# Graph layer on one core: edge products moved two steps ahead, sums moved in front of the moments, relus in front of deviation and normalisation

## The chip, the cores and the metric

The kernel runs on one core of a Trainium2 chip. Its time is the device time of one execution in microseconds (us). Before the change three executions took 821.25, 822.94 and 825.37 us; the median is 822.94 us.

## What is computed

The inputs are 6250 nodes with 256 features, 100000 edges with 64 features each, and two weight matrices. Cut to what matters, the reference is:

```python
src = edge_index[0]
sums = segment_sum(edge_attr, src, num_segments=n)
counts = segment_sum(ones, src, num_segments=n)
edge_attr_agg = sums / maximum(counts, 1.0)[:, None]
combined = concatenate([x, edge_attr_agg, u[batch]], axis=1)      # 256 + 64 + 128 columns
h = relu(combined @ W1 + b1)                                      # 512 hidden
y = x + (h @ W2 + b2)                                             # 256 out
out = (y - mean(y)) / sqrt(var(y) + 1e-05)                        # per node
```

## The kernel before

**Stages.** The kernel first sorts the edges into rows by node (up to about 450 us), then adds the rows up with one-hot products (to about 690 us), and then runs the layers for all nodes (from 690 us to the end at 819.4 us). Everything that the change touches lies in this last stage. The product of the node features with the first 256 rows of W1, with the bias and the part of `u` in it, was made earlier and lies in `pre`.

**Steps.** The stage has 25 steps (`STEPS`); step g handles 250 nodes (two columns of 125). Five engines each run their own list of work in order, and semaphores tie them together. Of step g these are the parts, by the names of the code:

- `split_means` (VectorE, L1236 to L1244) makes a high and a low part of the edge means of two steps at once, so it runs in every second step only.
- `transpose_means` (TensorE, L912) turns the parts, `save_aggt` (ScalarE, L697) copies them to SBUF as `aggt`.
- `first_layer_edges` (TensorE, L922 and L924) multiplies them with the edge rows of W1: 8 products into one of two PSUM buffers `h_p`. The text calls them the edge products.
- `hidden_sum` (VectorE, L1231) adds `h_p` to `pre`, in two instructions. The text calls them the sums.
- `relu` (ScalarE) has three instructions: one over all 1000 columns into `h_high` (L703), then two that apply the relu to `pre` itself (L708). It waits for the sums and, since there are two buffers of h, for the second layer of two steps before.
- `low_hidden` (GpSimd, L605) takes the low part of h as `pre` less `h_high`, two instructions; `add_b2` (GpSimd, L596) adds a bias to a later step's x.
- `second_layer` (TensorE, L940): 24 products into PSUM, `y`.
- `moments` (VectorE): z = y + x (L1251), the statistics (L1256) and mean and variance `mv` (L1260). It waits for the second layer and until the stored output of two steps before has left the buffer z, of which there are two.
- `deviation` (ScalarE, L712): the square root `std`. `finish_norm` (VectorE): the reciprocal `rstd` (L1264) and `shift` (L1266). `normalize` (ScalarE, L718): two instructions on z. `store_step` (SyncE, L514): two DMAs of z to the output.

**The order of the work around the change** is written out by hand, per engine:

- TensorE, iteration g: transposes of step g+2, edge products of step g+1, second layer of step g.
- VectorE, step g: split (g even, up to g = 20), moments of g, sums of g+2, reciprocal and shift of g.
- ScalarE, step g: deviation of g, copy `aggt` of g+3, relus of g+2, normalisation of g. Its first 20 steps are a loop of two turns with ten steps each.
- GpSimd, step g: low part of h of g, then the bias of g+3. SyncE: the stores.

The edge products of one step wait until the sums of two steps before have emptied their `h_p` and until their own `aggt` is copied.

Of the kernel before, what the change touches and what calls it, by code (L numbers as in the profile page):

```python
# [113 lines left out]
STEPS = COLS // 2  # L114
# [5 lines left out]
def build(nc, x, src, attr, u, w1, b1, w2, b2, out):  # L120
# [12 lines left out]
    with ctx:  # L133
# [481 lines left out]
        def _(act):  # L615
# [78 lines left out]
            def save_aggt(g, b):  # L694
                act.wait_ge(s_aggt_p, g + (1 + PAIR))
                act.wait_ge(s_h_p, g + 1)
                nc.scalar.copy(aggt[b][:, :], aggt_p[b]).then_inc(s_aggt, 1)  # L697

            def relu(g, b):
                act.wait_ge(s_hsum, g * 2 + (2 + 4))  # L700
                act.wait_ge(s_y, g + 1)
                act.sem_inc(s_own_act, 1)
                nc.scalar.activation(h_r[b][0][:, :], pre[:, bass.ds(g * (KH * NW), KH * NW)], ACT.Relu).then_inc(s_h, 1)  # L703
                act.wait_ge(s_h, g + 1)
                act.sem_inc(s_own_act, 1)
                for c in range(2):
                    half = pre[:, bass.ds(g * (KH * NW) + c * (KH * NP), KH * NP)]
                    nc.scalar.activation(half, half, ACT.Relu).then_inc(s_relu, 1)  # L708

            def deviation(g, b):  # L710
                act.wait_ge(s_mv, g * 2 + 2)
                nc.scalar.activation(std[0:NP, b, :], mv[0:NP, b, :, 1], ACT.Sqrt,  # L712
                                     bias=eps_col[0:NP, :]).then_inc(s_std, 1)

            def normalize(g, b):
                act.wait_ge(s_shift, g + 1)
                for c in range(2):
                    nc.scalar.activation(z[b][0:NP, c * DIM:(c + 1) * DIM], z[b][0:NP, c * DIM:(c + 1) * DIM],  # L718
                                         ACT.Identity, scale=rstd[0:NP, b, c:c + 1],
                                         bias=shift[0:NP, b, c:c + 1]).then_inc(s_out, 1)  # L720

            def step(g, b, left=STEPS):
                deviation(g, b)
                if left > 3:
                    save_aggt(g + 3, 1 - b)
                if left > 2:
                    relu(g + 2, b)
                normalize(g, b)

            save_aggt(0, 0)  # L730
# [4 lines left out]
            with act.Fori(0, PAIRS) as m:  # L735
                for s in range(PAIR):
                    step(m * PAIR + s, s % 2)
# [4 lines left out]
        def _(pe):  # L742
# [163 lines left out]
            def transpose_means(g, b):  # L906
                if g >= 2:
                    pe.wait_ge(s_aggt, g - 1)
                pe.wait_ge(s_mean_lo, g // 2 + 1)
                for c in range(2):  # L910
                    both = mean_parts[g // 2 % 2][0:NP, g % 2 * 2 + c, :, :].rearrange("p s f -> p (s f)")
                    last = nc.tensor.transpose(aggt_p[b][:, c * NP:(c + 1) * NP], both.bitcast(F32), ident[0:NP, 0:NP])  # L912
                last.then_inc(s_aggt_p, 1)

            def first_layer_edges(g, b):
                pe.wait_ge(s_aggt, g + 1)
                if g == 1:
                    pe.wait_ge(s_agg, 6)
                pe.wait_ge(s_hsum, g * 2 + 2)
                for k in range(KH):  # L920
                    at = k // 2 * 512 + k % 2 * NW
                    nc.tensor.matmul(h_p[b][:, at:at + NW], w1er[0][:, k * P:(k + 1) * P], aggt[b][:, :],  # L922
                                     start=True, stop=False)
                    last = nc.tensor.matmul(h_p[b][:, at:at + NW], w1er[1][:, k * P:(k + 1) * P], aggt[b][:, :],  # L924
                                            start=False, stop=True)
                last.then_inc(s_h_p, 1)

            def second_layer(g, b):
                if g == 0:
                    pe.wait_ge(s_agg, BANKS)  # L930
                pe.wait_ge(s_h, g + 1)
                pe.wait_ge(s_z, g * 2 + 2)
                for c in range(2):
                    for part in range(2):
                        if part == 1:
                            pe.wait_ge(s_h_lo, g * 2 + (c + 1 + 4))
                        for k in range(KH):
                            at = (c * KH + k) * NP
                            for w_part in range(2 - part):
                                last = nc.tensor.matmul(y_p[b][0:NP, c * DIM:(c + 1) * DIM],  # L940
                                                        h_r[b][part][:, at:at + NP],
                                                        w2r[w_part][:, k * DIM:(k + 1) * DIM],
                                                        start=(part == k == w_part == 0), stop=(part == 1 and k == KH - 1))
                last.then_inc(s_y, 1)

            transpose_means(0, 0)
            transpose_means(1, 1)
            first_layer_edges(0, 0)
            for g in range(STEPS):
                if g + 2 < STEPS:  # L950
                    transpose_means(g + 2, g % 2)
                if g + 1 < STEPS:
                    first_layer_edges(g + 1, 1 - g % 2)
                second_layer(g, g % 2)

        @block.vector
        def _(dve):
# [269 lines left out]
            def hidden_sum(g, b):  # L1227
                dve.wait_ge(s_h_p, g + 3)
                both = pre[:, bass.ds(g * (2 * KH * NP), 2 * KH * NP)].rearrange("p (c k n) -> p k c n", c=2, n=NP)
                for r in range(2):  # L1230
                    nc.vector.tensor_tensor(  # L1231
                        both[:, 2 * r:2 * r + 2, :, :],
                        h_p[b][:, r * 512:r * 512 + 2 * NW].rearrange("p (k c n) -> p k c n", k=2, c=2),
                        both[:, 2 * r:2 * r + 2, :, :], ALU.add).then_inc(s_hsum, 1)

            def split_means(q):  # L1236
                b, n = q % 2, min(4, COLS - q * 4)
                if q >= 2:
                    dve.wait_ge(s_aggt_p, 2 * q - 2 + PAIR)
                whole = means[0:NP, q * 4 * FEAT:(q * 4 + n) * FEAT].rearrange("p (c f) -> p c f", f=FEAT)  # L1240
                high, low = mean_parts[b][0:NP, 0:n, 0, :], mean_parts[b][0:NP, 0:n, 1, :]
                nc.vector.tensor_copy(high, whole).then_inc(s_mean_hi, 1)
                dve.wait_ge(s_mean_hi, q + 1)
                nc.vector.tensor_tensor(low, whole, high.bitcast(F32), ALU.subtract).then_inc(s_mean_lo, 1)  # L1244

            def moments(g, b, before):
                dve.wait_ge(s_xb, g * 2 + 2)
                dve.wait_ge(s_y, g + 3)
                dve.wait_ge(s_store[b], before * 16 + 32)
                for c in range(2):  # L1250
                    nc.vector.tensor_tensor(z[b][0:NP, c * DIM:(c + 1) * DIM], y_p[b][0:NP, c * DIM:(c + 1) * DIM],  # L1251
                                            xs[0:NP, bass.ds(g * (2 * DIM) + c * DIM, DIM)],
                                            ALU.add).then_inc(s_z, 1)
                dve.wait_ge(s_z, g * 2 + (2 + 4))
                for c in range(2):
                    nc.vector.bn_stats(stats[0:NP, b, c, :], z[b][0:NP, c * DIM:(c + 1) * DIM]).then_inc(s_stats, 1)  # L1256
                dve.wait_ge(s_stats, g * 2 + 2)
                dve.sem_inc(s_own_dve, 1)
                for c in range(2):
                    nc.vector.bn_aggr(mv[0:NP, b, c, :], stats[0:NP, b, c, :]).then_inc(s_mv, 1)  # L1260

            def finish_norm(g, b):
                dve.wait_ge(s_std, g + 1)
                nc.vector.reciprocal(rstd[0:NP, b, :], std[0:NP, b, :]).then_inc(s_rstd, 1)  # L1264
                dve.wait_ge(s_rstd, g + 1)
                nc.vector.scalar_tensor_tensor(shift[0:NP, b, :], mv[0:NP, b, :, 0], -1.0, rstd[0:NP, b, :],  # L1266
                                               ALU.mult, ALU.mult).then_inc(s_shift, 1)

            def step(g):
                if g % 2 == 0 and 2 * (g // 2 + 2) < STEPS:  # L1270
                    split_means(g // 2 + 2)
                moments(g, g % 2, g // 2 * 2)
                if g + 2 < STEPS:
                    hidden_sum(g + 2, g % 2)
                finish_norm(g, g % 2)

            for k in (6, 7, 0, 1):
# [32 lines left out]
```

## Time and profile before

The profiled execution took 821.18 us, 1.76 us under the median of the three runs. Its span, from the first to the last instruction, is 819.4 us; the other 1.8 us lie around it.

| what | before |
| --- | --- |
| median of the runs | 822.94 us |
| profiled execution, its span | 821.18 us, 819.4 us |
| TensorE, VectorE busy | 741.4 us (90%), 721.8 us (88%) |
| ScalarE, GpSimd busy | 490.2 us (60%), 413.0 us (50%) |
| granted TensorE clock, mean | 0.987 |
| start of the last stage's sums of counts | 689.64 us |
| first relu of the steps loop (step 2's, L703) | 706.92 us |
| last relu (step 24's, L703) | 806.78 us |

PE is TensorE, DVE VectorE, ACT ScalarE, POOL GpSimd, SP SyncE. PE and PEld in the rows by stretches are TensorE's products and weight loads. A group's row has the busy us, the mean ns of one and the idle us before. A row of the timeline has the start, the length, the engine, the line, the operation, the tiles it writes and reads with their shapes, and how many instructions were merged into it; in brackets stand idle time before it and what ended that. The busy shares over the whole span say little on the last stage, where the five engines work in another balance than before.

### The profile page before, as it was taken

To read this page: it belongs to the slowest core of one execution; us is meant where nothing else is said; L and a number is where in the kernel's file an instruction comes from. 1 tells how busy PE (TensorE), PEld (TensorE's weight loads), DVE (VectorE), ACT (ScalarE), POOL (GpSimd) and SP (SyncE) were. 2 spreads that over 40 slices of the span, in tenths; PEclk is the share of its full clock that TensorE was granted. 3 is DMA by queue.
4 is the path that set the end of the run, shared out by engine and by line. 5 is a ranking of instruction groups with operands and counts; after the bars stand their busy time and mean duration, and the time that the engine had idled before them with its cause. 6 is when DMAs were issued, how large, how long until landed. Compare 5 with 4: busy or idle time off the path is not lost.

```text
span 819.4 us, 32086 instructions
## 1 busy us (share of the span) xinstructions
PE 741.4 (90%) x11366; PEld 712.9 (87%) x11367; DVE 721.8 (88%) x2349; ACT 490.2 (60%) x998; POOL 413.0 (50%) x410
## 2 busy tenths in 40 slices
PE   5798999999999999999999878989887987999995
PEld 3597988899999999999999778989887987888994
DVE  8899999999999999999995498989898987889885
ACT  1254665666666666666667545555554553788875
POOL 4065666677777777777777120000010000788883
PEclk9999999999999999999999999999999999999999
DMA  6365675666765666666654789999997770012122
GB/s 209 112 211 183 194 191 165 212 200 199 206 232 206 205 208 223 215 206 202 221 201 157 250 267 283 285 287 285 284 289 226 231 245 21 27 51 64 51 63 65
DMA packets 75279, 156.31 MB, mean 191 GB/s; under 512 B 11476, under 2 KB 51669, under 8 KB 75114
## 3 DMA queue, kind: packets, MB, share of 16 engines
q1 hardware_dynamic: 58346, 102.33, 42.0%
q0 software_dynamic: 16896, 53.54, 18.2%
q8 instruction: 16, 0.26, 0.1%
q14 instruction: 21, 0.17, 0.1%
HBM read 95.47 MB, written 60.37 MB: 190 GB/s over the span
## 4 chain that ended last, share of the span: by engine, by line
PE 46%; DVE 34%; issue 7%; DMA 6%; ACT 5%; SPq 1%; ACTq 0%; POOL 0%; DVEq 0%; POOLq 0%
PE ps L823 26%; DVE onehot L1192 18%; PE ps L759 8%; PE ps L886 5%; DVE perm L1097 5%; DMA out<-z 2%; DVE pre L1231 2%; ACT h_high L703 2%; ACT z L718 1%; DVE attr_buf L1012 1%; DVE attr_buf L1006 1%; DMA where_d<-where 1%; ACT pre L708 1%; DVE z L1251 1%; DVE stats L1256 1%
## 5 line engine op out<-in xcount | busy, mean ns | idle before, releaser
L576 POOL DMA_INDIRECT sorted_rows<-payload,idx x264 | 299.9, 1136 | 145.1 <-ACT payload L626 65.7
L823 PE MATMUL ps<-attr_buf,perm 128*128 128x198 bf16 x3168 | 306.6, 254 | 1.2 <-ACT attr_buf L619 1.2
L626 ACT CAST payload<-ps 128x792 bf16<-128x792 f32 x264 | 213.4, 834 | 146.9 <-PE ps L823 143.2
L823 PEld LDWEIGHTS ps<-attr_buf,perm 128*128 128x128 bf16 x3168 | 291.8, 97 | 6.9 <-issue 1.5
L1097 DVE TENSOR_SCALAR perm<-place_of,pos 128x512 bf16<-128x512 int16 x792 | 246.7, 370 | 7.9 <-PE ps L823 4.2
L1192 DVE TENSOR_SCALAR onehot<-node_of,sup 128x256 bf16<-128x256 int16 x903 | 197.1, 290 | 45.0 <-PE ps L886 25.5
L886 PE MATMUL ps<-sup,onehot 128*128 128x64 bf16 (+1 forms) x6192 | 194.5, 193 | 32.1 <-DVE onehot L1192 27.1
L886 PEld LDWEIGHTS ps<-sup,onehot 128*128 128x128 bf16 x6192 | 192.0, 97 | 34.8 <-issue 34.8
L684 ACT ACTIVATE apart<-node_of,sup 128x256 bf16<-128x256 int16 x129 | 65.6, 508 | 101.6 <-PE ps L886 99.8
L605 POOL TENSOR_TENSOR h_low<-pre,h_high 128x500 fp32r<-128x500 f32 x50 | 62.3, 1267 | 100.7 <-ACT pre L708 100.4
L596 POOL TENSOR_TENSOR xs<-xs,b_all 125x256 f32<-125x256 f32 x50 | 38.1, 783 | 132.9 <-DMA xs<-in_x 132.9
L759 PE MATMUL ps<-xt,w1x 128*128 128x125 f32 x800 | 100.1, 279 | 0.7 <-ACT xt L631 0.7
L759 PEld LDWEIGHTS ps<-xt,w1x 128*128 128x128 f32 x800 | 95.2, 195 | 1.5 <-ACT xt L631 1.1
L1006 DVE TENSOR_TENSOR attr_buf<-attr_buf 128x576 f32<-128x576 f32 x88 | 65.9, 750 | 7.9 <-DMA attr_buf<-in_edge_attr 7.8
L637 ACT ACTIVATE pre<-ps,hid_bias 128x125 f32 (+1 forms) x200 | 56.9, 375 | 19.2 <-PE ps L759 19.2
L1012 DVE TENSOR_TENSOR attr_buf<-attr_buf 128x576 f32<-128x576 f32 x88 | 65.4, 744 | 0.0
L687 ACT ACTIVATE onehot<-apart 128x256 bf16<-128x256 bf16 x129 | 53.8, 417 | 4.1
L940 PE MATMUL ps<-w_high,h_high 128*125 128x256 f32 x200 | 50.3, 284 | 1.2 <-ACT h_high L703 0.8
L940 PE MATMUL ps<-w_low,h_high 128*125 128x256 f32 x200 | 49.6, 280 | 0.0
L940 PE MATMUL ps<-w_high,h_low 128*125 128x256 f32 x200 | 34.2, 292 | 8.6 <-POOL h_low L605 8.5
L940 PEld LDWEIGHTS ps<-w_high,h_high 128*125 128x125 f32 x200 | 37.2, 186 | 1.8 <-ACT h_high L703 1.0
L940 PEld LDWEIGHTS ps<-w_high,h_low 128*125 128x125 f32 x200 | 26.7, 185 | 12.4 <-POOL h_low L605 11.9
(147 smaller groups left out, 600.4 us busy)
## 6 DMA issues: line engine op xcount, KB each, us to landing
sup<-sorted_rows SPq DMA_DIRECT2D x129, 396.0 KB, 4.1
attr_buf<-in_edge_attr SPq DMA_DIRECT2D x43, 576.0 KB
xs<-in_x SPq DMA_DIRECT2D x10, 560.0 KB
out<-z SPq DMA_DIRECT2D x25, 224.0 KB
x_stage<-in_x SPq DMA_DIRECT2D x47, 112.0 KB
sorted_rows<-payload,idx POOLq DMA_INDIRECT x264
pre<-jump_d SPq DMA_DIRECT2D x1, 1560.0 KB, 10.5
pre<-first_d SPq DMA_DIRECT2D x1, 780.0 KB, 7.3
```

What stands on the lines that cost most here:

```text
L576: pool.indirect_dma_start(out=sorted_rows, out_offset=bass.IndirectOffsetOnAxis(ap=idx[:, n:n + 1], axis=0), in_=payload[s][:, :], in_offs ...
L605: nc.gpsimd.tensor_tensor(h_r[b][1][:, at:end], pre[:, g * KH * NW + at:g * KH * NW + end], h_r[b][0][:, at:end].bitcast(F32), ALU.subtrac ...
L626: nc.scalar.copy(payload[s][:, :].rearrange("p (r w) -> p r w", w=PART), slots_p[s % PSUM_BUFS]).then_inc(s_pay, 1)
L684: nc.scalar.activation(apart[k // 2 % 2][:, :], node_of[:, :], ACT.Abs, scale=-1.0, bias=place_in[k][:, ACT_SLOT, :]).then_inc(s_apart, 1)
L759: last = nc.tensor.matmul(pre_p[b][:, k * NP:(k + 1) * NP], w1x[:, c, k * P:(k + 1) * P], xt[b][:, c, :], start=(c == 0), stop=(c == KX - 1))
L823: last = nc.tensor.matmul(slot_p[s % PSUM_BUFS][r].rearrange("p (h f) -> p h f", f=PLANE), places, parts(a, t * CB + s), start=(t == 0 and ...
L886: last = nc.tensor.matmul(ps[:, bass.ds(at[k] + h * 512, width)], onehot[k % HOT_BUFS][:, r, h * P:(h + 1) * P], sup[k][:, r, part * PLANE ...
L940: last = nc.tensor.matmul(y_p[b][0:NP, c * DIM:(c + 1) * DIM], h_r[b][part][:, at:at + NP], w2r[w_part][:, k * DIM:(k + 1) * DIM], start=( ...
L1006: nc.vector.tensor_tensor(left, whole, high, ALU.subtract).then_inc(s_rest, 1)
L1012: nc.vector.tensor_tensor(low, left, middle, ALU.subtract).then_inc(s_low, 1)
L1097: last = nc.vector.tensor_scalar(perm[s][:, t, :], place_of[:, :], pos[:, bass.ds(c * CT + (t * CB + s), 1)], None, ALU.is_equal)
L1192: last = nc.vector.tensor_scalar(onehot[k % HOT_BUFS][:, r, :], node_of[:, :], place_in[k][:, r, :], None, ALU.is_equal)
```

## The change

Three lists get another order; no instruction of the computation is added or dropped.

- TensorE, iteration g: transposes of g+3, edge products of g+2, second layer of g. The transposes of step 2 and the edge products of step 1 come ahead of the loop.
- VectorE, step g: split, sums of g+2, moments of g, reciprocal and shift of g.
- ScalarE, step g: copy `aggt` of g+3, relus of g+2, deviation of g, normalisation of g.

```diff
             def step(g, b, left=STEPS):
-                deviation(g, b)
                 if left > 3:
                     save_aggt(g + 3, 1 - b)
                 if left > 2:
                     relu(g + 2, b)
+                deviation(g, b)
                 normalize(g, b)
...
             first_layer_edges(0, 0)
+            transpose_means(2, 0)
+            first_layer_edges(1, 1)
             for g in range(STEPS):
+                if g + 3 < STEPS:
+                    transpose_means(g + 3, 1 - g % 2)
                 if g + 2 < STEPS:
-                    transpose_means(g + 2, g % 2)
-                if g + 1 < STEPS:
-                    first_layer_edges(g + 1, 1 - g % 2)
+                    first_layer_edges(g + 2, g % 2)
                 second_layer(g, g % 2)
...
             def step(g):
                 if g % 2 == 0 and 2 * (g // 2 + 2) < STEPS:
                     split_means(g // 2 + 2)
-                moments(g, g % 2, g // 2 * 2)
                 if g + 2 < STEPS:
                     hidden_sum(g + 2, g % 2)
+                moments(g, g % 2, g // 2 * 2)
                 finish_norm(g, g % 2)
```

VectorE's list in step 0, before (split, moments, sums, reciprocal, shift; what an instruction waits for stands in brackets, s_h_p is set by the edge products, s_y by the second layer, s_store0 by the stores, s_std by the deviation):

```order
L1242 CAST mean_parts<-means 125x4x64 [waits s_aggt_p]
L1244 TENSOR_TENSOR mean_parts<-means,mean_parts 125x4x64 [waits s_mean_hi]
L1251 TENSOR_TENSOR z<-ps,xs 125x256 [waits s_store0,s_y,s_xb]
L1256 BN_STATS stats<-z 125x6 [waits s_z]
L1260 BN_AGGR mv<-stats 125x2 [waits s_stats]
L1231 TENSOR_TENSOR pre<-ps,pre 128x2x2x125 [waits s_h_p]
L1264 RECIPROCAL rstd<-std 125x2 [waits s_std]
L1266 SCALAR_TENSOR_TENSOR shift<-mv,rstd 125x2 [waits s_rstd]
```

The same step in the change (the lines of VectorE's code are two further down):

```order
L1244 CAST mean_parts<-means 125x4x64 [waits s_aggt_p]
L1246 TENSOR_TENSOR mean_parts<-means,mean_parts 125x4x64 [waits s_mean_hi]
L1233 TENSOR_TENSOR pre<-ps,pre 128x2x2x125 [waits s_h_p]
L1253 TENSOR_TENSOR z<-ps,xs 125x256 [waits s_store0,s_y,s_xb]
L1258 BN_STATS stats<-z 125x6 [waits s_z]
L1262 BN_AGGR mv<-stats 125x2 [waits s_stats]
L1266 RECIPROCAL rstd<-std 125x2 [waits s_std]
L1268 SCALAR_TENSOR_TENSOR shift<-mv,rstd 125x2 [waits s_rstd]
```

The sums stood between the statistics and the reciprocal, and now stand ahead of z. Each of the rows of z, BN_STATS, BN_AGGR and the sums is the first of two instructions, and the second, without a wait, is left out.

ScalarE's list at the head of the loop, before (s_mv is set by mv, s_hsum by the sums):

```order
L712 ACT_TABLE_LOAD
L712 ACTIVATE std<-mv,eps_col 125x2 [waits s_mv]
L695 REGISTER_ALU
L696 REGISTER_ALU [waits s_aggt_p]
L697 CAST aggt<-ps 128x250 [waits s_h_p]
L700 ISA
L701 REGISTER_ALU [waits s_hsum]
L703 ISA [waits s_y]
L703 ACTIVATE h_high<-pre 128x1000
L708 ACTIVATE pre<-pre 128x500 [waits s_h]
```

The same place in the change:

```order
L696 REGISTER_ALU [waits s_aggt_p]
L697 ACT_TABLE_LOAD
L697 CAST aggt<-ps 128x250 [waits s_h_p]
L700 ISA
L701 REGISTER_ALU [waits s_hsum]
L703 ISA [waits s_y]
L703 ACTIVATE h_high<-pre 128x1000
L708 ACTIVATE pre<-pre 128x500 [waits s_h]
L711 ISA
L712 ACT_TABLE_LOAD
L712 ACTIVATE std<-mv,eps_col 125x2 [waits s_mv]
```

The square root went behind the relus, and the loop's body holds two loads of ScalarE's function table in place of one; both stand in the first of the ten steps of a turn.

## Rows read from the trace of the kernel before

**Rows 1.** 800 to 810 us: busy us by engine, then clock, DMA share, GB/s.
```profile
800.00:810.00 10.00, 7.72 (x60) 7.01 (x59) 6.67 (x21) 8.13 (x16) 6.05 (x6) 1.00 0.17 54
```

**Rows 2.** The chain that ended last, 717 to 727 us: start, us, what.
```profile
717.05 0.77 DVE z L1251 x2
...
718.99 1.16 DVE pre L1231 x2
...
720.35 1.05 ACT h_high L703
...
724.02 1.91 DMA out<-z
...
726.05 0.77 DVE z L1251 x2
```

**Rows 3.** Timeline of ScalarE, 749 to 757 us.
```profile
749.53 1.08 ACT L718 ACTIVATE z<-z,shift,rstd 125x256 f32<-125x256 f32 x2
750.63 1.28 ACT L712 ACT_TABLE_LOAD   x1
751.92 0.29 ACT L712 ACTIVATE std<-mv,eps_col 125x2 f32<-125x2 f32 x1
...
752.57 1.04 ACT L703 ACTIVATE h_high<-pre 128x1000 fp32r x1
753.73 1.13 ACT L708 ACTIVATE pre<-pre  x2
754.77 1.08 ACT L718 ACTIVATE z<-z,shift,rstd 125x256 f32<-125x256 f32 x2
755.75 0.28 ACT L712 ACTIVATE std<-mv,eps_col 125x2 f32<-125x2 f32 x1
755.94 0.35 ACT L697 CAST aggt<-ps 128x250 fp32r<-128x250 f32 x1
756.33 1.05 ACT L703 ACTIVATE h_high<-pre 128x1000 fp32r x1
```

**Rows 4.** Timeline of VectorE, 754.8 to 758 us.
```profile
754.88 1.23 DVE L1231 TENSOR_TENSOR pre<-ps,pre 128x500 f32<-128x500 f32 x2
756.07 0.17 DVE L1264 RECIPROCAL rstd<-std 125x2 f32<-125x2 f32 x1
756.26 0.65 DVE L1266 SCALAR_TENSOR_TENSOR shift<-mv,rstd 125x2 f32<-125x2 f32 x1
756.84 0.28 DVE L1242 CAST mean_parts<-means 125x256 fp32r<-125x256 f32 x1
757.16 0.85 DVE L1244 TENSOR_TENSOR mean_parts<-means,mean_parts 125x256 fp32r<-125x256 f32 x1
```

**Rows 5.** Timeline of GpSimd at the same time.
```profile
754.43 2.47 POOL L605 TENSOR_TENSOR h_low<-pre,h_high 128x500 fp32r<-128x500 f32 x2 [1.34 <-ACT pre L708]
```

**Rows 6.** Timeline of all engines in the last step, 814.9 to 815.7 us.
```profile
814.90 0.30 ACT L712 ACTIVATE std<-mv,eps_col 125x2 f32<-125x2 f32 x1 [2.65 <-DVE mv L1260]
815.22 0.17 DVE L1264 RECIPROCAL rstd<-std 125x2 f32<-125x2 f32 x1 [0.36 <-ACT std L712]
815.42 0.16 DVE L1266 SCALAR_TENSOR_TENSOR shift<-mv,rstd 125x2 f32<-125x2 f32 x1
815.62 0.60 ACT L718 ACTIVATE z<-z,shift,rstd 125x256 f32<-125x256 f32 x1 [0.43 <-DVE shift L1266]
```

**Rows 7.** Groups by shape, VectorE, 700 to 800 us: the full casts of the split.
```profile
L1242 DVE CAST mean_parts<-means 125x256 fp32r<-125x256 f32 x10 | 5.7, 575 | 0.0
```

**Rows 8.** First and last relu of the steps loop, timeline of ScalarE.
```profile
706.92 1.04 ACT L703 ACTIVATE h_high<-pre 128x1000 fp32r x1 [0.83 <-DVE pre L1231]
...
806.78 1.04 ACT L703 ACTIVATE h_high<-pre 128x1000 fp32r<-128x1000 f32 x1 [0.96 <-DVE pre L1231]
```

**Rows 9.** Timeline of TensorE: the first products of two iterations that follow without a wait.
```profile
748.42 0.38 PE L912 MATMUL ps<-ident,mean_parts 125*128 125x125 f32 x2
...
752.51 0.38 PE L912 MATMUL ps<-ident,mean_parts 125*128 125x125 f32 x2
```

## The prediction

> **What bounds the kernel now.** I read the chain of waits of the last stage first. In it one pattern comes back: z of a step, statistics, the sums of two steps ahead, the relus, the normalisation, the store, and then z of the step two later, which needs the same buffer. From one z to that next one it takes 726.05 - 717.05 = 9.00 us, 4.50 a step; 1.91 of it is the stored output on its way [rows 2]. Next I looked at what the engines could do if nothing waited. Two iterations of TensorE that follow each other without a wait start 752.51 - 748.42 = 4.09 us apart [rows 9]. So TensorE is not what ends a step now, though not far from it. Between the first and the last relu of the loop lie 806.78 - 706.92 = 99.86 us for 22 steps, 4.54 each [rows 8], which agrees with the chain.
>
> **What the change removes.** The sums and the relus leave the chain of the buffer z: statistics, root, reciprocal, shift, normalisation and store now follow directly. The sums with what follows them to the start of h take 720.35 - 718.99 = 1.36 us [rows 2]; with the relus' 2.2 us (below) some 3.5 of the 9.0 us go from that chain, so it no longer bounds.
>
> **What it adds: a ring between VectorE and ScalarE.** Each engine takes its list in order. ScalarE now has the relus of g+2 in front of the root of g. VectorE then waits for that root before it makes the reciprocal and the shift, and behind these, in the next step, stand the split and the sums of g+3. The relus of g+3 wait for those sums. So sums, relus, root, reciprocal, shift, (split,) next sums follow one another, step after step, and nothing in that ring can be overlapped. Before, the root stood ahead of the relus and was done while VectorE made the sums.
>
> I go round the ring once, from R, the start of a relu's h_high:
>
> - The halves of `pre` start 753.73 - 752.57 = 1.16 later, and the next instruction 754.77 - 753.73 = 1.04 after these [rows 3]: the root at R + 2.20. Mean and variance are ready earlier: z to the instruction behind them takes 718.99 - 717.05 = 1.94 [rows 2], and z starts before R, right behind the sums.
> - Reciprocal 815.22 - 814.90 = 0.32 after the root, shift 0.20 after that [rows 6]: issued at R + 2.72.
> - Here GpSimd comes in. Its low part starts 754.43 - 753.73 = 0.70 after the start of the halves [rows 3, 5], at R + 1.86, and has two instructions of 2.47 / 2 = 1.24 [rows 5], so the first ends at R + 3.10. A shift issued while GpSimd works ends when that work does: the one at 756.26 took 0.65 and ended at 756.91, the low part at 756.90 [rows 4, 5], while with GpSimd idle it took 0.16 [rows 6]. So the shift ends at R + 3.12, against R + 2.88 without that wait.
> - ScalarE: normalisation 0.04 behind the shift [rows 6], copy of `aggt` 755.75 - 754.77 = 0.98 later, next h 756.33 - 755.94 = 0.39 after that [rows 3]: R + 4.53.
> - VectorE, without a split: the next instruction starts 0.08 ahead of the shift's end (756.84 against 756.91 [rows 4]), so the sums at R + 3.04; they last 1.23 [rows 4] and h follows 0.2 behind them [rows 2]: R + 4.5. So a **short step takes 4.53 us**, ScalarE's own list by a little.
> - With a split: 0.32 for the cast and 0.77 for the subtraction (its 0.85 less the 0.08 overlap) stand ahead of the sums [rows 4]: R + 5.6. The cast is of the kind that GpSimd can hold up, too, now behind the second low part, which ends at R + 4.34; held, it would cost about 1.0 more. The mean cast of the trace is 0.575, against 0.28 for one that is not held [rows 7, 4], so some are, mostly behind shorter work than here. I take 0.4, between 0 and 1.0. So a **long step takes 6.0 us**.
>
> Of the 22 steps between the first and the last relu, the even ones from 2 to 20 have a split: 10 long, 12 short. That is 10 x 6.0 + 12 x 4.53 = 114.4 us in place of 99.86: **+14.5**.
>
> TensorE's part of the change costs nothing inside the loop: its 4.09 us [rows 9] lie under the ring's step of 5.2 on average, and the edge products of g+2 wait for a copy made just ahead of R, so that the second layer ends near R + 4.1, before the next h in either kind of step. GpSimd's list (2.47 for the low part [rows 5] and the bias) has room as well. Were the ring gone, TensorE would be next.
>
> **Table loads.** The loop's turn begins with the copy and then takes the root, and has two loads of the function table in place of one, so 4 for 2. In the trace a normalisation with a load behind it is 751.92 - 749.53 = 2.39 ahead of the root, without one 0.98: a load costs 1.41 [rows 3]. Loads ahead of the root of steps 0 and 10 lie on the ring: 2 x 1.41. The one ahead of the copy in step 10 meets a long step, in which ScalarE has about 1.05 to spare, and costs 0.36; the one in step 0 lies beside the second layer of step 0. Together **+3.2**; the least is 0, if the idle time takes them.
>
> The Trainium skill (ScalarE: Activation LUTs, section What ACT_TABLE_LOAD costs) gives a load 1283 ns and behind it a drain of about 1380 ns, 2.66 us for every switch. Here the load's row has the same 1.28, but the root follows 1.29 after the load's start [rows 3], so this trace does not show the drain; by the page the term would be an estimated 6.9 and the sum 3.7 more.
>
> **The ends.** At the start, relu 2 no longer waits for moments and sums of step 0 (720.35 - 717.05 = 3.3 [rows 2]). Against that the second layer of step 0 now stands behind edge products that wait for the copy behind relu 0: 1.16 + 1.04 + 0.39 [rows 3] and about 1.0 for 8 products (8 of the 34 in 4.09 us [rows 9]), some of it beside the low part, for which that layer waited anyway. I take **-1.5**, between -3.3 and -0.3. At the end, from the last relu, I change nothing: the last steps hang on the store and the statistics as before.
>
> **The sum.** 14.5 + 3.2 - 1.5 = +16.2, on the profiled execution of 821.2 us: 837.4. The median of the runs is 1.8 higher than that execution; I keep the sum and leave that to the range. What a measurement of this kernel can tell from no change is about 0.5%, 4 us; this is 2.0%.
>
> Upper bound: every cast held (10 x 6.6 + 12 x 4.53 = 120.4, +20.5), loads 3.2, start -0.3: +23.4, 844.6. Lower: neither shift nor cast held. Then h follows at 2.88 + 0.04 + 1.37 = 4.29, and with a split at 2.80 + 1.09 + 1.23 + 0.2 = 5.32; 12 x 4.29 + 10 x 5.32 = 104.7, +4.8; with loads and start as above +6.5, 827.7.
>
> **The rivals.**
>
> 1. **The ring closes without the port waits and the loads are covered.** +4.8 - 1.5 = +3.3, 824.5: within 0.5%. For it: the phase of GpSimd against VectorE is worked out from other steps, and a later low part would let the shift pass. Against it: the low part follows the relu by a fixed 0.70, and in a step longer than before GpSimd is idle by then.
> 2. **Faster: the ring does not bind, and TensorE becomes the bound.** With the chain of z gone each step takes 4.09 us: 22 x 4.09 = 90.0, -9.9, with the start -11.4: 809.8. This decides once the ring, with every second step carrying a split, falls under 4.5 on average; that needs the root to be done before the relus are, or the sums to pass the wait for the root. The high busy share of all engines would then pay. Against it: each list is in order, and even its lower bound is (4.29 + 5.32) / 2 = 4.8.
> 3. **TensorE's clock falls.** TensorE would be busy 4.09 of 5.2 us, 79%. The granted clock was 1.00 (2.4 GHz) in a stretch with 7.72 busy of 10 us [rows 1], so I see no reason for it. At 1.2 GHz each iteration would take up to twice 4.09, 22 x 8.2 = 180, near 900. The Trainium skill (TensorE: Matmul & The Clock Gate, part 1) has the clock set by how busy the engine was lately, which speaks against more idle time; these rows do not show a fall.
>
> That the change does not do what it says I leave out: the lists show the new order on each engine.
>
> **How the numbers follow.** The forecast has 0.83, rival 1 0.08, rival 2 0.07, rival 3 0.02. Faster 0.07 (rival 2), within 0.5% 0.08 (rival 1), slower 0.85. The range goes from 825, where rival 1 lies, to 845, the upper bound; it leaves out rivals 2 and 3 and something beyond the bounds.
>
> **What would show it.** In the changed profile VectorE's reciprocal waits for the root in nearly every step, ScalarE's h waits for the sums in the long steps only, h to h alternates near 4.5 and near 6 us, shifts take about 0.4, TensorE's busy share of the stage falls, and no z waits for a store. Four table loads stand in the stage. Wrong would be: z still waiting for the store (then the chain of z was not what I took it for), h to h near 4.1 in all steps (rival 2), or a steady 4.5 (rival 1).

## The result and the profile after

The change makes the kernel slower: 840.76 us (four runs, 837.83 to 842.95) against 822.88 us before, a ratio of 1.0207 with a 95% interval of 1.0178 to 1.0236. The forecast was 837.4 us, range 825 to 845.

The profiled execution took 841.67 us, its span is 839.9 us, 20.5 more than before. I cut both spans at the stage's first transpose on TensorE (693.50 before, 695.74 after) and at the first and last relu of the loop [rows 8]:

| part of the span | before | after | difference |
| --- | --- | --- | --- |
| up to the stage's first transpose | 693.50 | 695.74 | +2.24 |
| from there to the relu of step 2 | 13.42 | 12.54 | -0.88 |
| 22 steps, relu 2 to relu 24 | 99.86 | 117.78 | +17.92 |
| relu 24 to the end | 12.62 | 13.84 | +1.22 |

The first part is the same code in both. Over all kernels of this study, which share it, that first transpose stands between 693.2 and 698.7 us, so its 2.24 belongs to the run and not to the change.

The loss sits in the 22 steps. This is the timeline of ScalarE after the change, one long and one short step (compare [rows 3]):

```profile
720.21 1.04 ACT L703 ACTIVATE h_high<-pre 128x1000 fp32r x1 [1.62 <-DVE pre L1233]
721.36 1.13 ACT L708 ACTIVATE pre<-pre  x2
722.40 0.28 ACT L712 ACTIVATE std<-mv,eps_col 125x2 f32<-125x2 f32 x1
723.38 1.09 ACT L718 ACTIVATE z<-z,shift,rstd 125x256 f32<-125x256 f32 x2 [0.69 <-DVE shift L1268]
724.38 0.34 ACT L697 CAST aggt<-ps 128x250 fp32r<-128x250 f32 x1
724.73 1.04 ACT L703 ACTIVATE h_high<-pre 128x1000 fp32r x1
...
726.93 0.28 ACT L712 ACTIVATE std<-mv,eps_col 125x2 f32<-125x2 f32 x1
727.90 1.09 ACT L718 ACTIVATE z<-z,shift,rstd 125x256 f32<-125x256 f32 x2 [0.69 <-DVE shift L1268]
...
730.86 1.04 ACT L703 ACTIVATE h_high<-pre 128x1000 fp32r x1 [1.62 <-DVE pre L1233]
```

From h to h it is 724.73 - 720.21 = 4.52 us without and 730.86 - 724.73 = 6.13 us with a split. In both, ScalarE stands 0.69 between root and normalisation, and in the long one another 1.62 in front of h for the sums. VectorE in the same time (compare [rows 4]; line numbers are two higher):

```profile
722.72 0.17 DVE L1266 RECIPROCAL rstd<-std 125x2 f32<-125x2 f32 x1 [0.90 <-ACT std L712]
722.91 0.42 DVE L1268 SCALAR_TENSOR_TENSOR shift<-mv,rstd 125x2 f32<-125x2 f32 x1
723.26 1.25 DVE L1233 TENSOR_TENSOR pre<-ps,pre 128x500 f32<-128x500 f32 x2
724.43 0.74 DVE L1253 TENSOR_TENSOR z<-ps,xs 125x256 f32<-125x256 f32 x2
...
727.24 0.17 DVE L1266 RECIPROCAL rstd<-std 125x2 f32<-125x2 f32 x1 [0.88 <-ACT std L712]
727.44 0.43 DVE L1268 SCALAR_TENSOR_TENSOR shift<-mv,rstd 125x2 f32<-125x2 f32 x1
727.79 0.28 DVE L1244 CAST mean_parts<-means 125x256 fp32r<-125x256 f32 x1
728.10 1.37 DVE L1246 TENSOR_TENSOR mean_parts<-means,mean_parts 125x256 fp32r<-125x256 f32 x1
729.39 1.25 DVE L1233 TENSOR_TENSOR pre<-ps,pre 128x500 f32<-128x500 f32 x2
```

VectorE waits 0.88 or 0.90 for the root in each of these steps, and the next sums come only behind it. The waits of the stage from 705 us on, summed (total, times, longest), show the two engines waiting for each other. Before the change two of these waits were next to nothing; the third, ScalarE's for the sums, stood at 12.7 us already:

```profile
DVE rstd L1264 <- ACT std L712: 0.7, 2, 0.4
...
ACT z L718 <- DVE shift L1266: 0.9, 2, 0.5
```

After it there is one more wait, to which the experiments come back: TensorE's edge products for the copy of `aggt`.

```profile
DVE rstd L1266 <- ACT std L712: 23.5, 25, 2.4
...
PE ps L922 <- ACT aggt L697: 17.1, 12, 1.8
ACT z L718 <- DVE shift L1268: 16.5, 25, 0.7
ACT h_high L703 <- DVE pre L1233: 14.7, 11, 1.6
```

TensorE is busy 15.84 of 20 us, 79%, at a granted clock of 1.00 (us busy by engine PE, PEld, DVE, ACT, POOL, then the clock):

```profile
720.00:740.00 20.00, 15.84 (x129) 14.99 (x127) 15.54 (x42) 14.81 (x28) 14.72 (x16) 1.00 0.13 41
```

### The profile page after: what moved, and what is told of

The parts are those of the page before. It is cut to its first block, busy times and chain, and to the rows that moved or that the text cites. A ratio compares the mean times of both kernels' runs of the same rounds, so it can differ in the third digit from the quotient of the medians.

```text
span 839.9 us, 32088 instructions
## 1 busy us (share of the span) xinstructions
PE 741.4 (88%) x11366; PEld 712.8 (85%) x11367; DVE 725.6 (86%) x2349; ACT 494.0 (59%) x1000; POOL 409.9 (49%) x410
## 4 chain that ended last, share of the span: by engine, by line
PE 45%; DVE 34%; issue 9%; ACT 7%; DMA 4%; SPq 1%; ACTq 0%; DVEq 0%; POOL 0%; POOLq 0%
PE ps L823 26%; DVE onehot L1194 18%; PE ps L759 8%; PE ps L886 6%; DVE perm L1099 5%; ACT h_high L703 3%; ACT pre L708 2%; DVE attr_buf L1014 2%; DVE pre L1233 2%; DVE attr_buf L1008 2%; DMA where_d<-where 1%; DVE shift L1268 1%; PE ps L750 1%; ACT z L718 1%; PE ps L776 1%
## 5 line engine op out<-in xcount | busy, mean ns | idle before, releaser
L576 POOL DMA_INDIRECT sorted_rows<-payload,idx x264 | 296.4, 1123 | 149.6 <-ACT payload L626 72.1
L922 PE MATMUL ps<-aggt,w1e_high 128*128 128x250 f32 x100 | 28.2, 313 | 19.1 <-ACT aggt L697 19.1
L922 PEld LDWEIGHTS ps<-aggt,w1e_high 128*128 128x128 f32 x100 | 19.9, 199 | 22.3 <-ACT aggt L697 22.3
L940 PEld LDWEIGHTS ps<-w_low,h_high 128*125 128x125 f32 x200 | 38.0, 190 | 0.0
```

The lines of the kernel that those rows point to most:

```text
L576: pool.indirect_dma_start(out=sorted_rows, out_offset=bass.IndirectOffsetOnAxis(ap=idx[:, n:n + 1], axis=0), in_=payload[s][:, :], in_offs ...
```

## The experiments

The theory is the ring: sums, relus, root, reciprocal, shift, (split,) next sums. The main rival is TensorE's new order, since the trace after the change shows 17 us of waits there. Times are medians, ratios stand to the kernel before. Steps and stages are read from the profiled executions; they are steadier than whole times, because the stages ahead vary by some us from run to run.

**TensorE's list undone** (edge products one step ahead again):

```diff
-            transpose_means(2, 0)
-            first_layer_edges(1, 1)
             for g in range(STEPS):
-                if g + 3 < STEPS:
-                    transpose_means(g + 3, 1 - g % 2)
                 if g + 2 < STEPS:
-                    first_layer_edges(g + 2, g % 2)
+                    transpose_means(g + 2, g % 2)
+                if g + 1 < STEPS:
+                    first_layer_edges(g + 1, 1 - g % 2)
                 second_layer(g, g % 2)
```

> The change with TensorE's list undone: transposes of g+2 and edge products of g+1 in front of the second layer of g, as before the change; VectorE's and ScalarE's lists stay as in the change. Theory (the ring lies between VectorE and ScalarE alone): steps stay at 4.5 and 6.1, 10.65 a pair, and the time within some 4 us of the change's, 837 to 845 us. Rival (the products moved ahead of the second layer cost the time): back to 820 to 828 us.

Measured: 839.39 us, ratio 1.0197 (1.0159 to 1.0235). The 22 steps take 117.59 us, against 117.78 in the change. VectorE's wait for the root is the same as in the change:

```profile
DVE rstd L1264 <- ACT std L712: 23.7, 25, 2.4
```

So the order on TensorE is not the cause. Its waits for the copy are idle time of an engine that had time.

**The root first again on ScalarE:**

```diff
                 if left > 3:
                     save_aggt(g + 3, 1 - b)
+                deviation(g, b)
                 if left > 2:
                     relu(g + 2, b)
-                deviation(g, b)
                 normalize(g, b)
```

> The change with one thing undone: on ScalarE the root (deviation) stands in front of the relus again, behind the copy of aggt; TensorE's and VectorE's lists stay as in the change. Theory (ring of sums, relus, root, reciprocal, split, next sums): the ring is open, since the root waits for the statistics alone; VectorE's own list then bounds, sums 1.17 + z to root 1.98 + 0.32 + 0.20 + shift about 0.3 + half a split of 1.1 to 1.6, 4.6 us a step or a little less, so 820 to 830 us. Rival (TensorE's new order is the cause: the second layer stands behind edge products that wait for a copy, 18.9 us of such waits in the trace of the change): nothing in TensorE's list changes, so the time stays within 5 us of 841.

Measured: 833.71 us, ratio 1.0126 (1.0100 to 1.0152). This fits neither: 7 us better than the change, but 4 above my range. A step takes 5.01 us on average. The chain of waits of that run shows what I had not listed:

```profile
727.27 0.77 DVE z L1253 x2
...
729.24 0.05 ACT std L712
...
729.51 1.05 ACT h_high L703
...
731.80 0.98 ACT z L718 x2
732.78 0.26 ACT aggt L697
...
733.09 0.38 PE ps L922
...
734.29 1.92 PE ps L940 x17
```

With the ring open, the second layer stands behind edge products that wait for the copy of `aggt`, and the copy stands behind the normalisation. From z at 727.27 to the z that follows that second layer, at 737.26 in the timeline, this chain has 10.0 us for two steps. Here the rival's wait does bind, once the ring is out of the way.

**The same with the copy taken one step earlier.** Transposes, copy and split each move one step (the split one pair) ahead:

```diff
-                if left > 3:
-                    save_aggt(g + 3, 1 - b)
+                if left > 4:
+                    save_aggt(g + 4, b)
                 deviation(g, b)
...
-                if g + 3 < STEPS:
-                    transpose_means(g + 3, 1 - g % 2)
+                if g + 4 < STEPS:
+                    transpose_means(g + 4, g % 2)
...
-                if g % 2 == 0 and 2 * (g // 2 + 2) < STEPS:
-                    split_means(g // 2 + 2)
+                if g % 2 == 0 and 2 * (g // 2 + 3) < STEPS:
+                    split_means(g // 2 + 3)
```

(and one transpose, one copy and one split more ahead of the loops)

> The run with the root first once more, and the transposes, the copy of aggt and the split each made one step (the split one pair) earlier. In that run a pair of steps took 10.0 us, and its trace reads as a chain: second layer, moments, root, relus, normalisation, copy of aggt, edge products, the second layer two steps on. Theory (that chain through the copy replaced the ring): with the copy a step earlier it opens, and VectorE's own list bounds, 3.83 without and 5.45 with a split as that trace shows them without waits, 9.3 a pair: 7 to 8 us less than 833.7, some 824 to 828 us. Rival (VectorE's list with its waits for the root is already the bound in that run): 832 to 835 us.

Measured: 822.83 us (10 runs), ratio 0.9989 (0.9973 to 1.0005): 11 us less than the run before it, 1 us below the range that I expected, and no difference to the kernel before. A step takes 4.52 us. The chain through the copy is shown by this, and so is that the change's other orders, sums in front of moments and products two ahead, cost nothing on balance: with the root in front of the relus and the copy in time they give the old time.

**VectorE's list undone** (moments in front of the sums again, with the relus still in front of the root):

```diff
                 if g % 2 == 0 and 2 * (g // 2 + 2) < STEPS:
                     split_means(g // 2 + 2)
+                moments(g, g % 2, g // 2 * 2)
                 if g + 2 < STEPS:
                     hidden_sum(g + 2, g % 2)
-                moments(g, g % 2, g // 2 * 2)
                 finish_norm(g, g % 2)
```

> The change with VectorE's order undone: moments in front of the sums again; TensorE's and ScalarE's lists stay as in the change. Theory (ring): now the moments lie in the ring as well, since the relus wait for sums that stand behind the moments and the reciprocal still waits for a root behind the relus: 1.86 + 1.17 + 0.2 + 2.2 + 0.52 + 0.35 and half a split of 1.6, about 7.0 us a step, some 875 to 885 us. Rival (TensorE's order is the cause): within 5 us of 841; a third reading, that the sums in front delay the moments and so cost time, would have it faster than 841.

Measured: 888.13 us, ratio 1.0777 (1.0739 to 1.0815), 3 us above my range. A step takes 7.26 us on average, against 7.0 expected. The steps without a table load show the ring more exactly: 6.32 us without and 7.93 with a split, where the terms above add up to 6.30 and, with 1.6 for a whole split, 7.90. The moments have joined the ring, and both engines wait more for each other:

```profile
DVE rstd L1266 <- ACT std L712: 66.1, 25, 4.2
ACT h_high L703 <- DVE pre L1233: 60.9, 23, 3.8
```

**TensorE's part alone** (VectorE's and ScalarE's lists as before the change; the two diffs of the change on them taken back):

> TensorE's part of the change alone: edge products two steps ahead, VectorE and ScalarE as before the change. Theory: the copy of aggt still stands behind the root of its step, so the next second layer stands behind edge products that wait for moments, root and copy: 2.0 + 0.3 + 0.4 + 1.0 behind a second layer of 2.85, about 6.5 us a step, some 860 to 870 us. Rival (more distance on TensorE is free or a gain): 815 to 825 us.

Measured: 875.29 us, ratio 1.0650 (1.0621 to 1.0679), slower than expected by 5. A step takes 6.82 us where I had 6.5. The edge products of two steps ahead wait for a copy that stands behind the root of the step in between, and the second layer behind them:

```profile
DVE z L1253 <- PE ps L940: 72.1, 23, 4.7
...
PE ps L922 <- ACT aggt L697: 54.1, 22, 2.7
```

So the parts of the change hang together: TensorE's part alone makes the copy late. In the whole change, where the copy stands ahead of the root, the same wait is 17.1 us, but the root behind the relus closes the ring. VectorE's part and ScalarE's part were not run alone.

**The split out of the ring** (behind the sums, ahead of the moments):

```diff
-                if g % 2 == 0 and 2 * (g // 2 + 2) < STEPS:
-                    split_means(g // 2 + 2)
                 if g + 2 < STEPS:
                     hidden_sum(g + 2, g % 2)
+                if g % 2 == 0 and 2 * (g // 2 + 2) < STEPS:
+                    split_means(g // 2 + 2)
                 moments(g, g % 2, g // 2 * 2)
```

> The change with VectorE's split of the means moved from in front of the sums to behind them, in front of the moments; all else as in the change. Theory (ring): the split leaves the ring and runs while ScalarE makes the relus, together with the moments it is then the longer way to the root: 1.17 + 1.1 to 1.6 + 1.98 + 0.52 + 0.35, a long step of 5.1 to 5.6 in place of 6.13, the short ones stay at 4.53: 5 to 10 us less, 831 to 836 us. Rival (VectorE is bound by its sum of work, wherever the split stands): no change, 839 to 842 us.

Measured: 838.11 us, ratio 1.0185 (1.0156 to 1.0213); the intervals of this and of the change overlap. In the profiles the 22 steps take 114.24 us in place of 117.78: short steps 4.53, long ones 5.74 in place of 6.13. The direction is the theory's; the time is 2 us above its range. The rows say why: the shift now meets the second low part of GpSimd and is held for longer:

```profile
733.12 0.17 DVE L1266 RECIPROCAL rstd<-std 125x2 f32<-125x2 f32 x1 [0.36 <-ACT std L712]
733.32 1.09 DVE L1268 SCALAR_TENSOR_TENSOR shift<-mv,rstd 125x2 f32<-125x2 f32 x1
```

**GpSimd's low part behind the shift:**

```diff
             def low_hidden(g, b):
+                if g >= 2:
+                    pool.wait_ge(s_shift, g - 1)
                 for c in range(2):
```

> The change as it is, but GpSimd starts the low part of a step only once VectorE has made the shift that the ring hangs on. Theory (GpSimd holds VectorE's shift for about 0.25 us in every step, and slows the subtraction of the split from 0.85 to 1.36): short steps go from 4.53 to about 4.3, long ones lose 0.25 to 0.8: 5 to 11 us less than 841, 830 to 836 us. Rival (the 0.43 of the shift and the 1.36 have nothing to do with GpSimd's low part, or the later low part delays the second layer): 839 us or more.

Measured: 837.34 us (833.05 to 839.36), ratio 1.0178 (1.0153 to 1.0203); the median lies between the two expectations. Its profile separates them: the shift takes 0.16 in all steps, short steps go from 4.52 to 731.04 - 726.78 = 4.26 us (h to h), long ones from 6.13 to 736.93 - 731.04 = 5.89.

```profile
733.75 0.16 DVE L1270 SCALAR_TENSOR_TENSOR shift<-mv,rstd 125x2 f32<-125x2 f32 x1
733.83 0.29 DVE L1246 CAST mean_parts<-means 125x256 fp32r<-125x256 f32 x1
734.15 1.39 DVE L1248 TENSOR_TENSOR mean_parts<-means,mean_parts 125x256 fp32r<-125x256 f32 x1
```

So GpSimd does hold the shift, for some 0.25 us of each step, and the subtraction stays at 1.39, since here, too, a low part runs when it starts.

**Sums three steps ahead.** From the run with the copy ahead, VectorE's sums go back behind the moments, but for one step later, so that the relus never need sums of their own step:

```diff
-                if g + 2 < STEPS:
-                    hidden_sum(g + 2, g % 2)
                 moments(g, g % 2, g // 2 * 2)
+                if g + 3 < STEPS:
+                    hidden_sum(g + 3, 1 - g % 2)
                 finish_norm(g, g % 2)
```

(and the sums of step 2 ahead of the loop)

> As the run with the copy ahead, and VectorE makes the sums of three steps ahead behind the moments, where they stood before the change, in place of two steps ahead in front of them: the relus need no sums of their own step, and the root is made while VectorE adds. Theory: no chain of more than one engine binds any more (z to z about 7.8 a pair), and a step costs what the fullest list costs, VectorE's 4.1 to 4.4 or TensorE's 4.1: 3 to 8 us less than before the change, 815 to 820 us. Rival (waits on GpSimd's port and the like keep VectorE at 4.5 whatever the order): 821 to 826 us, no difference to before.

Measured: 819.37 us (6 runs), ratio 0.9950 (0.9930 to 0.9969): faster than the kernel before by half a per cent, as expected and near the lesser end, and 21 us below the change. The 22 steps take 96.98 us, 4.41 each. VectorE waits for the root in five steps only, and not at all in a piece like this:

```profile
728.71 1.23 DVE L1235 TENSOR_TENSOR pre<-ps,pre 128x500 f32<-128x500 f32 x2
729.86 0.16 DVE L1268 RECIPROCAL rstd<-std 125x2 f32<-125x2 f32 x1
730.05 0.16 DVE L1270 SCALAR_TENSOR_TENSOR shift<-mv,rstd 125x2 f32<-125x2 f32 x1
730.16 0.76 DVE L1255 TENSOR_TENSOR z<-ps,xs 125x256 f32<-125x256 f32 x2
```

What is left are waits of ScalarE for VectorE's statistics (16.5 us over 14 steps) and of TensorE for GpSimd's low part (6.2). It was not tried what more distance there would give.

## Why the prediction was right, point by point

- **What bounded before.** The chain through the buffer z was there as read: before, z waited for a store 18 times, 11.3 us together; after the change one z does, in the last step (1.65, below). That it was the only bound is not shown. In the run with the copy ahead four z wait for a store, 3.9 us together, and a step still takes 4.52 us, so something else lay close behind it.
- **The ring** is shown: undoing TensorE's part leaves it (839.39 us), putting the moments into it adds 2 us a step, taking the root out of it ends it. Its steps came out as worked out: 4.52 for 4.53, 6.13 for 6.0. The reciprocal waits for the root in all 25 steps, as said.
- **The port.** The shift takes 0.43 for 0.40 expected, held by the first low part; with the low part behind it, it takes 0.16. The price of the split was nearly right in sum and put in the wrong place: no cast of the loop was held (0.28 each), but the subtraction behind it was, to the end of the second low part: 1.37 in place of 0.85 [rows 4]. The 0.85 was a held one already, behind the bias; alone it takes 0.43 (last section). The 0.4 that I took for held casts covered most of the 0.5 between the two.
- **The table loads** cost less than the 3.2 taken. A load ahead of the root makes its step 5.79 and 5.74 long in place of 4.52, 2.5 together; the one ahead of the copy in step 10 leaves its step at 6.18 against 6.13, so VectorE's split covered it. The four loads after the change:

```profile
704.67 1.28 ACT L697 ACT_TABLE_LOAD   x1
...
710.60 1.28 ACT L712 ACT_TABLE_LOAD   x1
...
760.98 1.28 ACT L697 ACT_TABLE_LOAD   x1
...
765.18 1.28 ACT L712 ACT_TABLE_LOAD   x1
```

  The Trainium skill's 2.66 us for a switch (ScalarE: Activation LUTs, section What ACT_TABLE_LOAD costs) is not what these rows show: a load on the path costs 1.41 us before [rows 3] and 1.25 after.
- **The steps together**: 14.5 + 3.2 = 17.7 forecast, 17.9 measured. So close a fit is in part luck: ten long steps at 6.13 in place of 6.0 cost 1.3 more than forecast, and the loads 0.7 less. The start then gave 0.6 less than forecast, and the end cost 1.2 that were not forecast (both below), so the stage as a whole lost 18.3 us where 16.2 were forecast. From median to median it is 17.9.
- **The start** was to give 1.5 and gave 0.88. The edge products of step 2 waited 1.76 for the copy, and behind that wait part of the first second layer ran at half the clock, which I had not counted (last section). In the run with GpSimd's low part behind the shift, whose code is the same up to there, the low clock came earlier (0.57 from 694 to 700), that layer ran at 1.00, and the same stretch took 705.04 - 693.57 = 11.47 us in place of 12.54. There the start gives 1.95, so its size hangs on where the low clock falls.
- **The end** was taken as unchanged and costs 1.22. The last z, of step 24, waits until the normalisation of step 22 and its store have left the buffer, before the change (1.81) as after it (1.65). That normalisation has always stood behind the relus of step 24, but now the root stands behind them, too, and it has to wait for the shift. So it starts 829.24 - 826.06 = 3.18 after the last relu in place of 808.97 - 806.78 = 2.19, which is 0.99 of the 1.22. The term that I put at nothing was a piece of the same ring. Before, then after:

```profile
808.97 1.08 ACT L718 ACTIVATE z<-z,shift,rstd 125x256 f32<-125x256 f32 x2
...
812.92 0.76 DVE L1251 TENSOR_TENSOR z<-ps,xs 125x256 f32<-125x256 f32 x2 [1.81 <-DMA out<-z]
```

```profile
829.24 1.10 ACT L718 ACTIVATE z<-z,shift,rstd 125x256 f32<-125x256 f32 x2 [0.70 <-DVE shift L1268]
...
833.42 0.76 DVE L1253 TENSOR_TENSOR z<-ps,xs 125x256 f32<-125x256 f32 x2 [1.65 <-DMA out<-z]
```

- **The rivals.** A ring without held instructions did not come about. TensorE's clock stayed at 1.00 in the loop, with the busy share that was forecast (79%). The faster rival, TensorE as the next bound at 4.09, needs a version in which nothing else waits; the best one found here has 4.41.
- **What I missed** is a chain that the change hides: second layer, moments, root, copy of `aggt`, edge products. In the prediction the copy was only checked for being in time inside the ring. The run with the root first fell outside its range for this chain, which there goes through the relus and the normalisation as well. Of the eight forecasts for the experiments two came out inside their ranges (TensorE's list undone, sums three steps ahead); the other six had the direction and missed the range by 1 to 5 us.

## What to carry to other kernels

When work is moved ahead on one in-order engine, write down the closed ring over all engines: each instruction's place in its list and what it waits for, once round to the same place a step later. Its length is a floor of the step, however much shorter the chain became that the move was meant for. Moving one engine's list by a step asked here for the small copies between the engines to move as well: the change gave 841 us, with its 0.3 us root moved 834, and with the 0.35 us copy, its transposes and the split moved too, 823. A wait that grows on an engine with time to spare proves nothing; undo that part alone and see.

## What the runs showed of the hardware that I had not expected

- VectorE's subtraction with two inputs in SBUF (125 x 256, f32) takes three lengths here, by what GpSimd does when it starts: 0.43 us with GpSimd idle (before, at 693.02), 0.85 behind one instruction of the bias (125 x 256) [rows 4], 1.37 behind one of the low part (128 x 500). It is held, as the shift is: it ends some 0.28 us after the GpSimd instruction that runs at its start, at 758.01 against 757.72 before and at 729.47 against 729.19 after, and it does so in all ten full-sized ones of either trace that meet GpSimd. The two GpSimd instructions, before and after:

```profile
756.86 0.86 POOL L596 TENSOR_TENSOR xs<-xs,b_all 125x256 f32<-125x256 f32 x1
```

```profile
727.81 1.38 POOL L605 TENSOR_TENSOR h_low<-pre,h_high 128x500 fp32r<-128x500 f32 x1
```

- TensorE's products behind the 1.76 us wait at the start first came 0.12 us apart and then, from 703.83 until 707.21, at half the rate, 0.21 us apart:

```profile
702.52 0.38 PE L922 MATMUL ps<-aggt,w1e_high 128*128 128x250 f32 x1 [1.76 <-ACT aggt L697]
...
703.83 0.41 PE L940 MATMUL ps<-w_high,h_high 128*125 128x256 f32 x1
...
707.21 0.28 PE L940 MATMUL ps<-w_high,h_high 128*125 128x256 f32 x1
```

  The granted clock was 0.50 from 704 to 707, the lower of its two levels, 1.2 GHz. That the wait is the cause is not shown. The clock was at 0.50 from 694 to 699 before the change, too, and from 697 to 700 after it, both behind a wait of 3.9 us; and with a wait of 1.52 us at the same place the run with GpSimd's low part behind the shift kept 1.00. Early in the loop of the run with the root first, waits of 1.70 us in every second step left the clock at the higher level, 2.4 GHz (1.00 from 720 to 740). In the run with the moments in front of the sums again, with waits of up to 5.0 us, it was 0.87 on average from 720 to 740. What else decides it these runs do not settle.
